# Graph attention with typed edges on eight cores: two masks for every head, pairs of chunks, bias in the operands, norm by unit

### Which function is being tuned?

```python
h = einsum('bnd,hde->bhne', x, W)                       # 4 heads of 64
weight = mask * (e_src[..., :, None] + e_dst[..., None, :])   # adj is 0 or 1
weight = leaky_relu(weight, 0.01); weight = where(adj == 0, -1e9, weight)
dst = einsum('bhij,bhje->bhie', softmax(weight), h) + bias
out = relu(dst) + h
out = (out - mean(out)) / sqrt(var(out) + 1e-6) * gamma + beta   # per head
x = layernorm(x + concat_heads(out))
```

### What was edited?

Head 1 is treated as the others (two masks). From unit 1 on, two chunks are masked by one instruction each for upper and lower, in three slots of two chunks. The bias is added by GpSimd to a copy `hb` of the features before the operands are made, so that the evacuation adds none. Bias, gamma and beta come as one row each and are spread to 128 partitions by products with ones. Statistics and norm go by unit. Six of the 128 compares move to VectorE, as does half of the lower operands of unit 0 and the last normalisation of the first half. The last unit's products go by destination tiles instead of by chunk first. Features are projected in order with their scores, the two passes share one block, and GpSimd's instructions take other places, as shown.

```diff
-WARM_BEATS = 80
-DVE_SHARE = [(0, 0, 0, 0)] * 8
-WHOLE_HEADS = (1,)
-FEATURE_ORDER = list(range(8, 16)) + list(range(8))
-MASK_SLOTS = 4
-LN_HEADS = [[(0, 2), (2, 2)], [(0, 2), (2, 1)]]
+WARM_BEATS = (40, 30)
+DVE_SHARE = [(0, 0, 0, 0)] * 2 + [(0, 1, 0, 0), (0, 0, 0, 1)] * 3
+PAIR_SLOTS = 3
+SCORE_SLOTS = 3
+VECTOR_LOWER = 2
...
-            for dst, src in ((biasB, bias), (gammaB, gamma), (betaB, beta)):
-                sp.dma_start(dst[:], src.rearrange("(o h) e -> o (h e)", o=1).to_broadcast([P, D])).then_inc(const_in, 16)
...
+            def with_bias(g):
+                pool.wait_ge(h_out, 4 * g + 4)
+                biases = biasB[:].rearrange("p (h e) -> p h e", h=H).unsqueeze(1).to_broadcast([P, 4, H, HO])
+                G.tensor_tensor(hb[:, 4 * g:4 * g + 4, :, 0:HO], hx[:, 4 * g:4 * g + 4], biases, ALU.add).then_inc(hb_done, 1)
...
             residual_in(0)
+            for n in range(3):
+                apply(n)
             residual_in(1)
-            head_apply(0, 0)
-            head_apply(0, 2)
-            head_apply(1, 0)
-            head_apply(1, 2)
+            for n in range(3, LAST):
+                apply(n)
...
+            for i in range(3):
+                last = nc.tensor.matmul(acc[:, MISC + i // 2, i % 2 * D:(i % 2 + 1) * D], one_row[:], const_rows[:, i],
+                                        start=True, stop=True)
+            last.then_inc(consts_full, 1)
...
+            for t0, nt in TAIL:
+                for q in range(Q):
+                    if t0 == 0 and q % 2 == 0:
+                        pe.wait_ge(gl_done, 4 * LAST + q + 2)
+                    for t in range(t0, t0 + nt):
+                        last = products(LAST, q, t)
+                last.then_inc(tail_full, 1)
...
+                last = V.tensor_tensor(g, u, m, ALU.bitwise_and)
+                if nq == 2:
                     last.then_inc(gl_done, 1)
-                    return
-                V.scalar_tensor_tensor(mask_words(Lm, k), u, 0xFFFFFFFF, edge_words(m), ALU.bitwise_xor,
-                                       ALU.bitwise_and).then_inc(gl_done, 1)
+                V.scalar_tensor_tensor(l, u, 0xFFFFFFFF, m, ALU.bitwise_xor, ALU.bitwise_and).then_inc(gl_done, 1)
...
-                chain(V.tensor_tensor(v, v, biasB[:, h * HO:(h + 1) * HO].unsqueeze(1).to_broadcast([P, nt, HO]), ALU.add))
...
+            for n in range(LAST - 1):
+                unit(n)
+                compare(n + 1, 2)
+                compare(n + 1, 3)
+                masks(n + 1, 2, 2)
+                if n >= 1:
+                    unit_factors(n - 1)
+                if n < 2:
+                    largest(2 * n)
+                    largest(2 * n + 1)
+                if n == 3:
                     score_guard()
...
+                compare(n + 2, 0)
+                compare(n + 2, 1)
+                masks(n + 2, 0, 2)
+
+            compare(LAST, 2)
+            compare(LAST, 3)
+            masks(LAST, 2, 2)
+            unit(LAST - 1)
+            unit_factors(LAST - 2)
+            look(6)
+            look(7)
+            edge_guard()
+            unit_factors(LAST - 1)
             out_factors(0, 0, HT, mv, rs2, std2, 1)
-            dve.wait_ge(res, 4)
+            dve.wait_ge(nm_done, 1)
+            for t in range(HT):
+                v = xr[:, t, :]
+                last = V.tensor_scalar(v, v, rs2[:, t:t + 1], nmr[:, 0, t:t + 1], ALU.mult, ALU.add)
+            last.then_inc(y_half, 1)
+
+            n, h = LAST, H - 1
+            dve.wait_ge(res, LAST)
             out_stats(1, 0, HT, 0, slice(0, h * HO))
```

More of the change, by code:

```diff
@@ L91, in fast_pass @@
     UNITS = HALVES * H
+    LAST = UNITS - 1
     E1 = HO + 1
@@ L230, in fast_pass, with masks_of, mask_words, edge_words @@
         flag_sum = sem("flag_sum")
[L231 to L239, removed]
+        def masks_of(n, q):
+            kp = 2 * n + q // 2
+            return (GL[kp % PAIR_SLOTS][:, j, q % 2] for j in range(2))
+        def mask_words(n, q, nq):
+            kp = 2 * n + q // 2
+            return (GL[kp % PAIR_SLOTS][:, j, q % 2:q % 2 + nq].rearrange("p w i c -> p (w i c)").bitcast(U32) for j in range(2))
+        def edge_words(half, q, nq):
+            return Mt[:, half, q:q + nq].rearrange("p w i c -> p (w i c)").bitcast(U32)
         def rows_of(t):
@@ L282, in _ @@
                              ).then_inc(xr_in[half], 16)
-            for n in range(H, UNITS):
+            for n in range(5, UNITS):
                 load_scores(n)
@@ L331, in residual_in, with apply @@
                     chain(G.tensor_tensor(v, v, betaB[:].unsqueeze(1).to_broadcast([P, 2, D]), ALU.add))
-            def head_apply(half, h0):
-                nh, index = dict(LN_HEADS[half])[h0], ln_index[half, h0]
-                k = HT * nh
+            def apply(n):
+                half, h = n // H, n % H
                 shape = [P, HT, HO]
[L338 to L349, removed]
+                pool.wait_ge(ln1, n + 1)
+                each = lambda t: t[:, n, :].unsqueeze(2).to_broadcast(shape)
+                v = hx[:, half * HT:(half + 1) * HT, h, :]
+                y = xr[:, half * HT:(half + 1) * HT, h * HO:(h + 1) * HO]
+                chain(G.tensor_tensor(v, v, each(lnM), ALU.subtract))
+                chain(G.tensor_tensor(v, v, each(rs1), ALU.mult))
+                chain(G.tensor_tensor(v, v, gammaB[:, h * HO:(h + 1) * HO].unsqueeze(1).to_broadcast(shape), ALU.mult))
+                G.tensor_tensor(y, y, v, ALU.add).then_inc(res, 1)
+                pool.wait_ge(res, n + 1)
+            chain(G.memset(ident[:], 0.0))
+            G.affine_select(out=ident[:], in_=ident[:], compare_op=ALU.not_equal, fill=1.0,
+                            base=0, pattern=[[-1, P]], channel_multiplier=1).then_inc(made, 1)
+            pool.wait_ge(made, 1)
             pool.wait_ge(x_in[2], 16)
@@ L353, in _ @@
                 load_edges(m)
+            pool.wait_ge(consts_set, 1)
+            pool.wait_ge(dset, 1)
+            for g in range(4):
+                with_bias(g)
             pool.wait_ge(bx_done, 1)
             for q in range(Q):
-                pool.wait_ge(h_out, FEATURE_ORDER.index(4 * q + 3) + 1)
-                chain(operands(0, 0, 4 * q, 4))
-                operands(0, 1, 4 * q, 4).then_inc(x_prep0, 1)
+                pool.wait_ge(hb_done, q + 1)
+                last = operands(0, 0, 4 * q, 4)
+                if q >= VECTOR_LOWER:
+                    chain(last)
+                    last = operands(0, 1, 4 * q, 4)
+                last.then_inc(x_prep0, 1)
                 pool.wait_ge(x_prep0, q + 1)
@@ L382, in _, with compare @@
             act.dma_start(wc[:], w_cols).then_inc(w_in, 16)
[L384 to L393, removed]
+            for i, src in enumerate((bias, gamma, beta)):
+                act.dma_start(const_rows[:, i], src.rearrange("(o h) e -> o (h e)", o=1)).then_inc(rows_in, 16)
+            def compare(n, q, c):
                 h, k = n % H, 4 * n + q
                 if n == 0:
-                    act.wait_ge(d_done, q + 1)
-                if q == 0:
+                    act.wait_ge(d_done, 4 * q + c + 1)
+                if q == 0 and c == 0:
                     if n < 2:
@@ L402, in compare @@
                         act.wait_ge(sB_in[n], 16)
-                wait(act, gl_done, k - 3)
-                for c in range(4 - DVE_SHARE[n][q]):
-                    last = nc.scalar.activation(Us[q][:, :, c], sB[:, h, :], ACT.Relu,
-                                                bias=dpos[:, h, 4 * q + c:4 * q + c + 1], scale=BIG, saturate=False)
-                last.then_inc(u_done, 1)
+                if c == 0:
+                    wait(act, gl_done, k - 3 if q % 2 or k == 4 else k - 2)
+                return nc.scalar.activation(Us[:, q, :, c], sB[:, n % SCORE_SLOTS, :], ACT.Relu,
+                                            bias=dpos[:, h, 4 * q + c:4 * q + c + 1], scale=BIG, saturate=False)
             def deviation(src, dst, src_sem, dst_sem, value, eps):
@@ L412, in deviation, with unit_deviation @@
                 nc.scalar.activation(dst, src, ACT.Sqrt, bias=eps[:, 0:1], scale=1.0).then_inc(dst_sem, 1)
-            def head_deviation(half, h0):
-                index, k = ln_index[half, h0], HT * dict(LN_HEADS[half])[h0]
-                deviation(lnV[:, index, 0:k], rs1[:, index, 0:k], var1, std1, index + 1, epsH)
-            def normalise(half, t0, nt, rs, value):
-                act.wait_ge(nm_done, value)
-                for t in range(t0, t0 + nt):
-                    v = xr[:, half * HT + t, :]
-                    last = nc.scalar.activation(v, v, ACT.Identity, bias=nmr[:, half, t:t + 1], scale=rs[:, t:t + 1])
-                last.then_inc(y_done, 1)
+            def unit_deviation(n):
+                deviation(lnV[:, n], rs1[:, n], var1, std1, n + 1, epsH)
@@ new lines, in factors, with sum_features @@
+            def factors():
+                act.wait_ge(dd_done, 1)
```

(120 more changed lines are left out.)

398 lines of the change are left out of this document (153 added, 245 removed).

### What does the profiler show before the change?

One profiled execution on the slowest core, in us unless ns is written; L12 is line 12 of the kernel. 1 busy time (PEld: TensorE's weight loads), 2 busy tenths in 40 slices (PEclk: granted clock), 3 DMA queues, 4 the chain that ended last, 5 costly groups with the idle time before them and its releaser, 6 DMA issues.

```text
span 257.9 us, 9562 instructions; the slowest of 8 cores (251.0 to 257.9 us)
## 1 busy us (share of the span) xinstructions
PE 207.5 (80%) x4370; PEld 197.4 (77%) x4370; DVE 174.9 (68%) x373; ACT 188.8 (73%) x171; POOL 123.4 (48%) x112
## 2 busy tenths in 40 slices
PE   8999899579585199999999999999996993768000
PEld 8698658568575199999999999999996993758000
DVE  1224876999121475589999899794389949857880
ACT  2499099999994576945999999999999910446400
POOL 1060026989999999998000980000006999370000
PEclk9957888866778668888888888889998897797855
DMA  6969999999999960000200000000000000002222
GB/s 129 267 55 75 73 87 81 116 106 113 111 72 150 260 183 10 3 3 3 86 3 5 4 5 3 3 5 3 3 3 3 3 5 1 3 3 81 84 81 94
DMA packets 7967, 15.30 MB, mean 59 GB/s; under 512 B 624, under 2 KB 5488, under 8 KB 7920
## 3 DMA queue, kind: packets, MB, share of 16 engines
q0 software_dynamic: 1152, 4.19, 20.7%
q1 hardware_dynamic: 6624, 10.16, 16.6%
q10 hardware_dynamic: 144, 0.26, 0.4%
HBM read 25.04 MB, written 2.16 MB: 105 GB/s over the span
## 4 chain that ended last, share of the span: by engine, by line
PE 63%; DVE 16%; POOL 8%; issue 7%; ACT 2%; DVEq 0%; POOLq 0%
PE acc L557 7%; PE acc L555 7%; PE acc L556 7%; PE acc L559 7%; PE acc L549 7%; PE acc L548 6%; PE acc L492 6%; PE acc L552 3%; PE acc L551 3%; PE acc L473 3%; PE acc L457 2%; DVE Lm L639 2%; ACT Us L405 2%; PE acc L481 2%; DVE st L703 2%
## 5 line engine op out<-in xcount | busy, mean ns | idle before, releaser
L405 ACT ACTIVATE Us<-sB,dpos 128x1024 fp8e4<-128x1024 f32 x128 | 172.5, 1589 | 17.2 <-DVE Lm L639 10.7
L555 PE MATMUL acc<-Xh,Gm 128*128 128x65 f16 x768 | 114.2, 205 | 13.0 <-DVE Lm L639 10.4
L557 PE MATMUL acc<-Xh,Lm 128*128 128x65 f16 x768 | 114.1, 205 | 3.7 <-issue 3.6
L556 PE MATMUL acc<-Xh,Gm 128*128 128x65 f16 x768 | 114.1, 206 | 2.9 <-issue 2.9
L559 PE MATMUL acc<-Xh,Lm 128*128 128x65 f16 x768 | 114.1, 206 | 0.0
L555 PEld LDWEIGHTS acc<-Xh,Gm 128*128 128x128 fp8e4 x768 | 81.2, 106 | 13.6 <-DVE Lm L639 10.9
L557 PEld LDWEIGHTS acc<-Xh,Lm 128*128 128x128 fp8e4 x768 | 81.1, 106 | 5.6 <-issue 5.6
L559 PEld LDWEIGHTS acc<-Xh,Lm 128*128 128x128 fp8e4 x768 | 81.0, 105 | 1.5 <-issue 1.5
L556 PEld LDWEIGHTS acc<-Xh,Gm 128*128 128x128 fp8e4 x768 | 80.7, 105 | 0.2 <-issue 0.2
L549 PE MATMUL acc<-Xh,Gm 128*128 128x130 f16 x256 | 51.3, 237 | 8.3 <-issue 8.3
L635 DVE TENSOR_TENSOR Gm<-Us,Mt 128x1024 uint32<-128x1024 uint32 x32 | 44.3, 1387 | 19.5 <-ACT Us L405 10.6
(11 more groups left out here) (129 smaller groups left out, 282.0 us busy)
## 6 DMA issues: line engine op xcount, KB each, us to landing
Mt<-adj_cols POOLq DMA_DIRECT2D x8, 512.0 KB, 26.6
sB<-score_rows SPq DMA_DIRECT2D x6, 512.0 KB, 14.8
xT<-x_cols SPq DMA_DIRECT2D x4, 512.0 KB, 9.0
xT<-x SPq DMA_DIRECT2D x2, 1024.0 KB, 46.5
out<-xT SPq DMA_DIRECT2D x1, 1024.0 KB, 4.5
out<-xT SPq DMA_DIRECT2D x1, 512.0 KB, 2.9
out<-xT SPq DMA_DIRECT2D x2, 256.0 KB, 2.2
wc<-w_cols ACTq DMA_DIRECT2D x1, 256.0 KB, 3.3
```

What stands on the lines that cost most here:

```text
L405: last = nc.scalar.activation(Us[q][:, :, c], sB[:, h, :], ACT.Relu, bias=dpos[:, h, 4 * q + c:4 * q + c + 1], scale=BIG, saturate=False)
L555: nc.tensor.matmul(to[:, 0:E1], upper, v[:, 0:E1], start=first, stop=False, skip_group_check=True)
L556: nc.tensor.matmul(to[:, 0:E1], upper, v[:, E1:2 * E1], start=False, stop=False, skip_group_check=True)
L557: nc.tensor.matmul(to[:, E1:2 * E1], lower, v[:, 2 * E1:3 * E1], start=False, stop=False, skip_group_check=True)
```

### How long did it take before?

| what | before |
|---|---|
| median of 3 runs | 258.56 us (257.91 to 261.92) |
| profiled execution | 257.91 us, span 257.9 us |
| busy TensorE / VectorE / ScalarE / GpSimd | 207.5 / 174.9 / 188.8 / 123.4 us |
| mean granted clock of TensorE on that core | 0.800 |

### Faster or slower?

Change in run time: +2.1%.

The changed kernel takes 262.59 us (median of 5 runs, 260.45 to 263.86) against 258.56 us, where 231 us was forecast. In some runs the cores of one die are slower than the others, and all ratios here compare the fast runs alone: 1.0208 of the kernel before, 95% interval 1.0141 to 1.0276. So it is slower; whether by more than 2% is open. The profiled execution took 260.45 us and spans 258.6 us on its slowest core.

What follows compares the result with a forecast made beforehand. VectorE was taken to become the limit: 59 us to unit 0's evacuation, six passes of 20.3 us (122) to 181, then about 30 and 15 to 226, plus about 5: 231 us, range 219 to 245.

Steps and rivals of the forecast that it cites:

- The wait for the constants goes: At unit 0's evacuation: the 6.80 us wait at its bias for the constants' broadcasts, which starves both other engines, disappears.
- Unit 0's evacuation at 59 us: At the front: a different order of projection and operands brings unit 0's evacuation from 74.7 to about 59 us.
- VectorE becomes the limit: VectorE gains eight lower masks (1.22 to 2.1 us), six compares (about 1 us) and half the final normalisation, becoming the limit.
- 20.3 us a pass: Six loop passes on VectorE: evacuation and statistics about 5.3, two mask pairs about 11, other work about 4; 122 us in all.
- The strongest way to the other side: GpSimd beside every mask: all take 2.1 us instead of 1.22, giving back 36 us, to 266 us; slower 0.02.
- Tail: After the loop: last mask pair through GpSimd's last apply about 30 us, two tail groups 15; old tail shortened by per-unit norms.
- Stores and closing waits, 5 us: At the kernel's end: stores and closing waits add about 5 us, from 226 to 231 us.

### Why was the prediction wrong?

The main cause of the outcome: VectorE became the engine that sets the pass (the time from one unit's evacuation, VectorE's reading of its sums out of PSUM, to the next), and GpSimd now works beside it in nearly every pass and holds up its instructions on SBUF data. Where that falls on the first ten microseconds of a pass (evacuation, statistics and the mask pair that TensorE waits for) the pass is stretched from about 18.6 us to between 22 and 24. With GpSimd's operands for two of the four heads left out (such a kernel computes something else), and VectorE's instructions unchanged, the second pass fell from 23.7 to 18.6 us on every core and the time from 1.021 to 0.988 of the kernel before. In the kernel before, the third and fourth pass took 16.8 and 18.7 us. A second cause, nearly as large, stands at the start: TensorE waits for the rows of bias, gamma and beta ahead of everything else. With only that moved behind the first scores the time was 0.994 of the kernel before. What the change won, 12.9 us in the first pass and the sixth, was lost in passes 2 to 5 (11.7 us) and at both ends (2.8 and 2.0).

The forecast added up 59 us to the first evacuation, six passes of 20.3 us, 45 us behind them, and 5 us for stores and closing waits. In the mean of the cores these took 75.2 us, 134.8 (without the last mask pair of 4.4 us, which was forecast behind the six), 41.0 with that pair, and 11.5 up to the median time. So the steps that failed are the first, 16 us too short, and the second, 13 us too short.

- **The wait for the constants goes: right.** The evacuation of unit 0 no longer waits 6.80 us for their broadcasts; the first pass fell from 31.9 to 23.1 us. But a new wait for them came at the start.
- **Unit 0's evacuation at 59 us: wrong by 16 us, the largest miss.** It came at 75.2 us in the mean of the cores, later than before (72.4). This figure was an estimate without a chain of rows under it. The change put TensorE's wait for the constant rows ahead of everything, and the granted clock was 0.51 (1.2 GHz) in the products behind it. With the constants spread after the first scores instead, ScalarE's first compare came at 15.7 us in the mean, nearly as before the change (15.4), the evacuation came 3.3 us earlier, and the time was 0.994 of the kernel before. Yet from that compare to the evacuation it took 56.3 us there and 57.0 before the change: the new order of projection and operands, which was to bring the 15.7 us, brought under 1. The change also put all sixteen tiles of features ahead of the maximum of the scores, which VectorE began to reduce at 45.2 us on the slowest core instead of 28.8; two operations on four elements stood over 2 us each there, beside GpSimd's bias additions. This rest of the 16 us was read from the trace, and no run took it apart.
- **VectorE becomes the limit: right.** Its busy time rose from 174.9 to 215.7 us, and its share of the chain of work that ended last from 16% to 50%. The forecast named head 1's lower masks, the compares and the normalisation; the trace adds statistics by unit.
- **20.3 us a pass: wrong, 22.9 in the mean of the first five.** The masks, charged 11 us with part of the contention in it, took 11.2, and other work the 4 us that it was charged. Evacuation and statistics, charged 5.3 us, which is their time with GpSimd idle, took 6.6; and VectorE waited 1.1 us for TensorE, for which the sum has no term. So contention was counted for the masks and put at nothing for the tiny sums: beside GpSimd a pair of masks took 5.8 us where 4.6 is its time alone, and one operation on eight elements 1.15 us instead of 0.17. The Trainium skill, on the page SBUF — State Buffer, section Who interferes with whom, says: "A DVE instruction with two SBUF inputs contends with a GpSimd instruction that reads SBUF", and that one of them then waits for the whole of the other. The trace agrees: the operation of 1.15 us ended 0.02 us after GpSimd's instruction beside it, as did all 91 such short operations that took over 0.3 us, within 0.04 us; and the evacuations' products with data in PSUM took 0.70 us with GpSimd busy or idle. Some of the 91 have a single tensor input, as the two of over 2 us at the start.
- **The strongest way to the other side: right in kind, its number near by luck.** The forecast named masks that all meet GpSimd, at 266 us; 262.6 was measured. It gave this 2 in 100. Of the 36 us that it charged for this the masks took about 15: the 28 masks of two chunks took 2.82 us in the mean on the slowest core, 2.29 alone. The late first evacuation made up for the rest. Nor was it the masks alone: the tiny operations and the wait for TensorE carried half of the 5.3 us between a second pass with GpSimd busy (23.84 us) and one with it idle (18.58).
- **Tail: mis-sized.** From the sixth pass's last mask pair to VectorE's end took 41.0 us, where 45 had been charged. The pass ahead of it, which the old norm of two heads held up, did fall, from 28.7 to 24.7 us; behind it the normalisation moved to VectorE took 6.1 us in eight operations, beside GpSimd's last apply.
- **Stores and closing waits, 5 us: right on the core, short for the time.** On the slowest core VectorE ended at 253.7 us and the span at 258.6. But that core ended 2.6 us after the mean, and the profiled execution took 1.9 us more than its span; that and the step to the median were not in the sum.

The rival accounts of the long pass were tried. With the second mask pair made ahead of the evacuation, VectorE no longer waited for TensorE in the loop on seven cores, yet no gain clear of noise is shown (1.011 against 1.021, intervals overlapping), since VectorE's own work, GpSimd beside it, nearly filled the pass; that order also brought VectorE waits of about 6 us in all for ScalarE. With 15.6 us of VectorE's busy time left out, but the order kept, 16.4 us came back as waits for TensorE, and the time fell by 1.2%. With TensorE kept at full clock by idle products in its wait for the second mask pair, the first pass stayed and the second fell by 1.0 us. Taking GpSimd's operands away gave back 3.1 us in the first pass and 5.1 in the second, more than any of these. TensorE's products waited on no core for GpSimd's operands, so the gain isn't that these came earlier.

That later passes are long for the same reason is read from the traces. The fourth pass of the changed kernel took 18.7 us on the two cores where GpSimd was busy for at most 1.2 of its first ten microseconds, and 22.3 to 23.7 us on the six where it was busy for 6.2 to 9.5 of them. No run took away GpSimd's applies of the norm, which lie there. The third pass stays open in part: it took 21.3 to 25.4 us with GpSimd busy for only 2.1 to 7.7 us of its first ten, and TensorE stood still for 0.5 to 4.4 us in it for a cause that the profile doesn't name. The sixth pass (24.7 us) holds three mask pairs and half of the last norm's statistics, and GpSimd had little part in it.

### What carries over to other kernels?

Before work is moved to VectorE, lay GpSimd's timeline beside it, and charge every instruction that works on SBUF data with its contended time, tiny ones too, above all those that another engine waits for. When a cycle and an engine's work stand nearly level, taking from one of them wins almost nothing; look for what stretches both. Read when the first stage ends from rows too: an estimate without them was the largest miss here. A wait at the start of a program can cost more than its length, as here, where TensorE's clock was low behind it.

### What did the hardware show beyond what was expected?

An operation of VectorE on 128x8 elements took 0.17 us with GpSimd idle and up to 1.15 us beside it in the changed kernel's second pass, so a string of seven such operations grew from about 1.0 to 2.7 us. How long such an operation takes goes by how much of GpSimd's instruction is left: over the eight cores all 91 that took over 0.3 us ended within 0.04 us after one. After 4.2 us of standstill TensorE's granted clock was 0.50 (1.2 GHz) for the next 4.8 us, in which 87 products took 55 ns each (4.78 us); with the wait filled by idle products and the clock at 1.00 they took 30 ns (67 in 2.00 us). The Trainium skill's page TensorE: Matmul & The Clock Gate, section HAM oscillation — how this bites in real kernels, tells of waits between bursts of products that throttle the array anew each time. The trace agrees in that pass, but the run with the wait filled shows that here it cost at most 1 us in each of the first two passes.
